# Attention prologue: norm and first projections in one block, first batch first, first halves of k and q first

## The chip, the cores and the metric

The kernel runs on one core of one Trainium2 chip. The metric is device time of one execution in microseconds (us), lower is better. Three runs of the kernel before took 2284.85, 2285.04 and 2286.21 us, median 2285.04 us. The engines named below are PE (matmuls and transposes; PEld is its weight load), DVE (vector), ACT (activations and copies), POOL, and SP, whose queue issues all DMAs here.

## The reference

Two layers in sequence; only the first operation of the first layer is touched, an attention over x of shape (2, 1024, 512) with 32 heads of 16 rows each. The kernel applies a layer norm ahead of it:

```python
q, k, v = (x @ wq), (x @ wk), (x @ wv)      # x: the normalised input; each reshaped to (b, s, 32, 16)
q, k = _apply_rotary(q, cos, sin), _apply_rotary(k, cos, sin)
scores = einsum('bqhd,bkhd->bhqk', q, k) / sqrt(16); scores = where(causal, scores, min)
out = einsum('bhqk,bkhd->bqhd', softmax(scores), v).reshape(b, s, d) @ wo
```

After it come a gated dense layer, a selective scan and a mixture of low-rank experts, in stages of their own, which the change doesn't touch.

## The kernel before

The attention stage has two blocks with a barrier between them; in a block each of the five engines has its own instruction stream, and semaphores alone order them.

**First block: the norm.** The 2048 tokens are 16 tiles of 128 (`ST` = 8 per batch), loaded as four transfers of four tiles (`TB` = 4, 1 MB each) into `probs`, seen as `xt`. For each four DVE takes mean and variance (L217, L220), ACT makes 1/sqrt (L236, L238), DVE normalises in place (L210), PE transposes each tile by four matmuls with the identity into a PSUM bank (L252, four banks in turn), and ACT copies the bank into `xnT` (L241), which holds both batches transposed. On DVE the normalisation of four tiles stands behind the statistics of the next four. SP also brings mask, rope table and a tile of ones in this block (L194 to L197). The barrier ends it.

**Second block: the attention.** Heads are worked in 8 groups of 8 heads, 4 groups per batch (`NG` = 8); `par` = 0 or 1 is the buffer of a group's k, q and weights. SP first loads the weights of two groups (L338). For each group k and q are projected in four units of 512 tokens, `units = ((1, 0), (1, 1), (0, 0), (0, 1))`, a pair of (1 for k or 0 for q, half of the batch). One unit runs through the engines by letters: `P` four matmuls on PE into one PSUM bank (L361), `a` ACT copies it to `q_raw` (L472), `b` DVE multiplies by cos and swaps neighbours (L556, L557), POOL multiplies by sin (L636), `d` DVE adds (L566), `e`, `f`, `g`, `h` split the fp32 result into three bf16 parts (L481, L574, L485, L578). Then SP sends the parts to a scratch in HBM (L298) and, once they have landed, gathers six pieces back into the rows of `k6` or `q6` (L285), which semaphores `rep[par][half]` count. SP's queue is in order: the send of the next unit stands behind the six gathers of this one. `v` projects and copies v, `t` and `w` turn it.

The order of these letters is written out by hand. For the first group, which has no other work beside it, it is

```python
PROJECT = "PPPPab" + "PPPPdaebfgh" * 3 + "PPPPdvefgh" + "twPPPPvtw"
```

and every engine walks this string, doing the letters it owns. Then the maxima of the first quad (four heads) run: PE forms k·q for 38 score tiles (L394, masks L397), DVE reduces each (L594), and splits the row maxima into three parts (L601 to L613), which SP copies into extra rows of `q6` (L308). The first maxima read only first halves and wait for `rep[0][0]`; from unit `FIRST_LATE` on they wait for `rep[0][1]`. With the maxima in place the scores (L427), exponentials (L520) and weighted sums (L441) follow, quad after quad, with the letters of the next group's projections mixed in by the strings FIRST and SECOND.

Of the kernel before, what the change touches and what calls it, by code (L numbers as in the profile page):

```python
# [23 lines left out]
B = 2  # L24
# [53 lines left out]
SECOND = "SPPSSSPSPMSMvSSMSMWSMSMSSMSMSMWMMtMwSMWMSMSMSMPMMWMMSSMWMSMSSMSMPMMPMMWMMPMSMSSMSMSMWMSWTSSWvSSStSWSwWW"  # L78
PROJECT = "PPPPab" + "PPPPdaebfgh" * 3 + "PPPPdvefgh" + "twPPPPvtw"
ORDERS = (FIRST, SECOND)  # L80
# [35 lines left out]
def from_on(count, n):  # L116

    return not isinstance(count, int) or count >= n


# [18 lines left out]
def attention_stage(nc, ctx, ps, ident_f, x, w_qkv, rope, ident, masks, att_o, att_l):  # L139


    with ExitStack() as mem:
# [39 lines left out]
        scratch = nc.dram_tensor("split_parts", (2, 3, GH, HD, S), BF16, kind="Internal").ap()  # L182
        c = semaphores(nc, ctx, "ac", "ident const cast ones ones_in")
        n = semaphores(nc, ctx, "an", "x0 x1 x2 x3 stats aggr lnv rstd xn tr ev")
# [3 lines left out]
        with nc.Block() as block:  # L188
            @block.sync
            def _(sp):  # L190
                sp.dma_start(ident_f[:], ident).then_inc(c.ident, 16)
                for g, s in enumerate((n.x0, n.x1, n.x2, n.x3)):
                    sp.dma_start(xt[:, TB * g:TB * g + TB, :], x[g].rearrange("(t p) d -> p t d", p=P)).then_inc(s, 16)
                sp.dma_start(mask_f[:], masks).then_inc(c.const, 16)  # L194
                sp.dma_start(cos_sin[:], rope).then_inc(c.const, 16)
                sp.wait_ge(c.ones, 1)
                sp.dma_start(k6[QK:QK + 3, :, :], ones3.unsqueeze(1).broadcast_to([3, 2 * GH, S])).then_inc(c.ones_in, 16)  # L197
                sp.wait_ge(c.const, 32)
                sp.wait_ge(c.ones_in, 16)

            @block.gpsimd
            def _(pool):
                pool.memset(vh[:, :, :, HD:VW], 1.0)

            @block.vector
            def _(dve):
                def normalise(g):
                    dve.wait_ge(n.rstd, g + 1)
                    for t in range(TB * g, TB * g + TB):
                        dve.tensor_scalar(xt[:, t, :], xt[:, t, :], mv[:, t, 0:1], rstd[:, t:t + 1],  # L210
                                          ALU.subtract, ALU.mult).then_inc(n.xn, 1)

                dve.memset(ones3, 1.0).then_inc(c.ones, 1)
                for g, s in enumerate((n.x0, n.x1, n.x2, n.x3)):
                    dve.wait_ge(s, 16)
                    for t in range(TB * g, TB * g + TB):
                        dve.bn_stats(st6[:, t, :], xt[:, t, :]).then_inc(n.stats, 1)  # L217
                    for t in range(TB * g, TB * g + TB):
                        dve.wait_ge(n.stats, t + 1)
                        dve.bn_aggr(mv[:, t, :], st6[:, t, :]).then_inc(n.aggr, 1)  # L220
                    if g:
                        normalise(g - 1)
                normalise(NB - 1)
                dve.wait_ge(c.ident, 16)
                dve.wait_ge(c.const, 32)
                dve.tensor_copy(ident_b[:], ident_f[:])
                dve.tensor_copy(mask_b[:], mask_f[:])

            @block.scalar
            def _(act):  # L230
                act.preload_act_table_set("natural_log_exp_and_others")
                for g in range(NB + 1):
                    if g < NB:
                        four = slice(TB * g, TB * g + TB)
                        act.wait_ge(n.aggr, TB * (g + 1))
                        act.activation(lnv[:, four], mv[:, four, 1], ACT.Ln, bias=LN_EPS).then_inc(n.lnv, 1)  # L236
                        act.wait_ge(n.lnv, g + 1)
                        act.activation(rstd[:, four], lnv[:, four], ACT.Exp, scale=-0.5).then_inc(n.rstd, 1)  # L238
                    for t in range(TB * (g - 1), TB * g) if g else ():
                        act.wait_ge(n.tr, t + 1)  # L240
                        act.activation(xnT[:, :, t * P:t * P + P],  # L241
                                       ps[:, t % 4, :].rearrange("p (c n) -> p c n", c=KC), ACT.Copy).then_inc(n.ev, 1)

            @block.tensor
            def _(pe):
                pe.wait_ge(c.ident, 16)
                for t in range(B * ST):
                    pe.wait_ge(n.xn, t + 1)
                    if t >= 4:
                        pe.wait_ge(n.ev, t - 3)  # L250
                    for k in range(KC):
                        mm = pe.transpose(ps[:, t % 4, k * P:k * P + P], xt[:, t, k * P:k * P + P], ident_f[:])  # L252
                    mm.then_inc(n.tr, 1)


        units = ((1, 0), (1, 1), (0, 0), (0, 1))
        NU = len(units)
        kept, rep, w_in = (a.kept0, a.kept1), ((a.rep00, a.rep01), (a.rep10, a.rep11)), (a.w0, a.w1)

# [13 lines left out]
        with nc.Block() as block:  # L273
            @block.sync
            def _(sp):
                def gather(Gn, par):

                    def bring(u):
                        w, tb = units[u]
                        half = slice(tb * BLK, tb * BLK + BLK)  # L280
                        sp.wait_ge(kept[tb], Gn * 32 + 16 * (u // 2 + 1))
                        if from_on(Gn, 2):
                            sp.wait_ge(a.scores, Gn * (2 * NSC) - 2 * NSC)
                        for row, part in enumerate((Q_PARTS, K_PARTS)[w]):
                            sp.dma_start((q6, k6)[w][row * HD:row * HD + HD, par * GH:par * GH + GH, half],  # L285
                                         scratch[w, part, :, :, half].rearrange("h r t -> r h t")).then_inc(rep[par][tb], 16)
                    return bring

                def split_out(Gn, par, last_too):
# [3 lines left out]
                    def send(u):  # L293
                        w, tb = units[u]
                        sp.wait_ge(a.lo, Gn * NU + u + 1)
                        if from_on(Gn, 1):
                            sp.wait_ge(rep[1 - par][tb], copied(Gn - 1, 1 - par))
                        sp.dma_start(scratch[w, :, :, :, tb * BLK:tb * BLK + BLK].rearrange("s h r t -> (h r) s t"),  # L298
                                     parts[:, tb, :, :]).then_inc(kept[tb], 16)
                        if last_too or u < NU - 1:  # L300
# [35 lines left out]

                for r in range(2):
                    sp.dma_start(w3[:, r, :, :, :], w_qkv[r]).then_inc(w_in[r], 16)  # L338
                walk(PROJECT, {"h": split_out(0, 0, True)})
# [6 lines left out]
            def _(pe):  # L346
# [110 lines left out]
                walk(PROJECT, {"P": first_chunk, "t": turn_values(0)})  # L457
                for n in range(NMAX - 1):
                    max_unit(0, 0, 0, 0)(n)
                max_turn(0)  # L460
                turn_groups(pe, quad)

            @block.scalar
            def _(act):
                def take(Gn, par):
# [9 lines left out]
                    def part1(u):  # L475
                        n = Gn * NU + u
                        act.wait_ge(a.rot, n + 1)
                        before = Gn * 2 + u // 2
                        if from_on(before, 1):
                            act.wait_ge(kept[units[u][1]], before * 16)  # L480
                        act.activation(parts[:, units[u][1], 0, :], q_rot[:], ACT.Copy).then_inc(a.hi, 1)  # L481

                    def part2(u):
                        act.wait_ge(a.rest, Gn * NU + u + 1)
                        act.activation(parts[:, units[u][1], 1, :], q_rest[:], ACT.Copy).then_inc(a.mid, 1)  # L485

# [52 lines left out]

                walk(PROJECT, take(0, 0))  # L540
                values(0, 0, 0)
# [3 lines left out]
            def _(dve):  # L545
                swap = [p ^ 1 for p in range(32)]

                def rope_and_split(Gn):
# [19 lines left out]
                    def rest(u):  # L568
                        n = Gn * NU + u
                        dve.wait_ge(a.hi, n + 1)  # L570
                        if from_on(n, 1):
                            dve.wait_ge(a.mid, n)
                            dve.wait_ge(a.lo, n)
                        dve.tensor_tensor(q_rest[:], q_rot[:], parts[:, units[u][1], 0, :], ALU.subtract).then_inc(a.rest, 1)  # L574

                    def last_part(u):
                        dve.wait_ge(a.mid, Gn * NU + u + 1)
                        dve.tensor_tensor(parts[:, units[u][1], 2, :], q_rest[:], parts[:, units[u][1], 1, :],  # L578
                                          ALU.subtract).then_inc(a.lo, 1)
# [41 lines left out]

                walk(PROJECT, rope_and_split(0))
                for n in range(NMAX - 1):
# [5 lines left out]
            def _(pool):  # L629
# [9 lines left out]
                def quad(G, r, x, follows, i):  # L639
                    if follows:  # L640
                        walk(ORDERS[x], {"b": sines(G + 1)})

                walk(PROJECT, {"b": sines(0)})
                turn_groups(pool, quad)
        clear(nc, (*a, *c, *n))

# [1261 lines left out]
```

## Time and profile before

| what | value |
|---|---|
| median of three runs | 2285.04 us |
| profiled execution, its own time | 2285.66 us |
| its span | 2283.9 us |
| PE busy, share of the span | 1931.1 us, 85% |
| DVE busy | 1692.8 us, 74% |
| ACT busy | 1169.0 us, 51% |
| POOL busy | 986.3 us, 43% |

The span is what the profiler saw from the first to the last instruction; 1.8 us of the execution lie around it. Times in rows count from the span's start. A timeline row has its start, the stretch it covers, engine, line, operation, what it writes and reads, how many instructions were merged, and in brackets how long the engine was idle before it and what ended that. SPq is SP's queue that issues DMAs; the stretch of such a row is the issuing, not the transfer. A windows row has, for each engine, busy us and the number of instructions in the stretch, then the granted TensorE clock as a share of full speed (the two levels are 1.2 and 2.4 GHz), the busy share of the DMA engines and what they moved.

### The profile page before, as it was taken

Reading aid. Unit: us, or ns where it says so; the run is one execution under the profiler, and the core shown is the slowest. Engines: PE = TensorE matmul, PEld = TensorE weight load, DVE = VectorE, ACT = ScalarE, POOL = GpSimd, SP = SyncE. Lnnn points to the kernel's source line nnn. Section 1 sums busy time; section 2 is a strip of 40 time slices with the busy share of each in tenths; the row PEclk is TensorE's granted clock in tenths of the full one; section 3 lists DMA queues with packets and bytes.
Section 4 is the critical chain, followed back from the end, with each engine's and each line's share of the span. In section 5 each row is a group of like instructions: output and inputs, shape, how many; then the busy total and the mean of one; then the engine's idle time right before and its main releaser. Section 6 shows DMA issues by size and latency. Waiting matters only on the chain. (4 is left out here: it accounts for less than half of the span.)

```text
span 2283.9 us, 29490 instructions
## 1 busy us (share of the span) xinstructions
PE 1931.1 (85%) x7500; PEld 815.3 (36%) x7500; DVE 1692.8 (74%) x2531; ACT 1169.0 (51%) x2435; POOL 986.3 (43%) x775
## 2 busy tenths in 40 slices
PE   5699999899999569857888888888898777758997
PEld 3244444344443135423333233333333222214543
DVE  5578678477677037574899989998999899963554
ACT  3166566565665423146677666666766654431111
POOL 1000000000000011120799989998999889961211
PEclk9799999999999779979999999999999898989999
DMA  4353253352350352022400040004000300013210
GB/s 153 70 89 77 51 89 72 58 89 52 58 94 7 72 148 67 5 73 75 181 29 28 19 181 21 26 28 176 28 28 23 152 16 9 9 48 146 86 67 28
DMA packets 89158, 155.66 MB, mean 68 GB/s; under 512 B 14703, under 2 KB 52335, under 8 KB 84288
## 3 DMA queue, kind: packets, MB, share of 16 engines
q1 hardware_dynamic: 89023, 154.08, 25.1%
q8 instruction: 59, 0.97, 0.2%
q14 instruction: 76, 0.61, 0.1%
HBM read 119.47 MB, written 34.08 MB: 67 GB/s over the span
## 5 line engine op out<-in xcount | busy, mean ns | idle before, releaser
L1383 POOL TENSOR_TENSOR hc<-hs,work 128x512 f32<-128x512 f32 x512 | 671.0, 1331 | 87.0 <-DVE hs L1483 78.8
L1161 PE MATMUL ps<-hc,identity 128*128 128x512 f32 x1024 | 549.0, 644 | 112.7 <-POOL hc L1383 103.0
L1326 ACT ACTIVATE ps<-dts,na 128x512 f32<-128x512 f32 x512 | 346.9, 684 | 208.1 <-DVE hs L1483 206.2
L520 ACT ACTIVATE probs<-ps 128x512 f32<-128x512 f32 (+1 forms) x608 | 316.0, 577 | 242.6 <-PE ps L430 148.4
L1161 PEld LDWEIGHTS ps<-hc,identity 128*128 128x128 f32 x1024 | 184.2, 198 | 459.9 <-POOL hc L1383 318.1
L1483 DVE TENSOR_TENSOR_SCAN hs<-ps,state,dbx 128x512 f32<-128x512 f32 x256 | 317.8, 1275 | 15.2 <-ACT ps L1326 11.4
L1483 DVE TENSOR_TENSOR_SCAN hs<-ps,dbx 128x512 f32<-128x512 f32 x256 | 305.0, 1212 | 13.4 <-ACT state L1282 5.6
L636 POOL TENSOR_TENSOR t_sin<-q_swap,cos_sin 128x512 f32<-128x512 f32 x32 | 41.6, 1300 | 615.1 <-DVE q_swap L557 615.1
L594 DVE TENSOR_REDUCE mx<-ps 128x1 f32<-128x512 f32 (+3 forms) x432 | 271.3, 666 | 34.5 <-PE ps L394 19.0
L394 PE MATMUL ps<-k,q 96*128 96x512 bf16 (+3 forms) x768 | 228.7, 340 | 18.6 <-DMA q<-split_parts 10.4
L1457 DVE TENSOR_TENSOR dbx<-ps,work 128x1024 f32<-128x1024 f32 x192 | 231.5, 1206 | 12.0 <-ACT ps L1277 12.0
L594 DVE TENSOR_REDUCE nm<-ps 128x1 f32<-128x384 f32 (+3 forms) x176 | 105.9, 640 | 162.1 <-PE ps L397 160.8
L427 PE MATMUL ps<-q,k 99*128 99x512 bf16 (+3 forms) x768 | 211.1, 329 | 15.9 <-DMA q<-m_parts 6.2
L361 PE MATMUL ps<-xnT,w 128*128 128x512 f32 (+1 forms) x384 | 202.7, 621 | 12.1 <-DMA w<-in_w_qkv 5.3
L441 PE MATMUL ps<-probs,va 128*32 128x512 f32 (+3 forms) x1536 | 160.0, 499 | 5.2 <-ACT probs L520 4.7
L1371 POOL TENSOR_TENSOR dbx<-u_sb,work 128x512 f32<-128x512 f32 x128 | 162.4, 1269 | 0.0
L394 PEld LDWEIGHTS ps<-k,q 96*128 96x128 bf16 x768 | 75.8, 100 | 173.6 <-DVE mx L594 90.5
L819 POOL TENSOR_TENSOR work<-x_sb,up 128x512 f32<-128x512 f32 x16 | 20.2, 1263 | 263.8 <-DVE up L853 263.8
L1653 PE MATMUL ps<-t_wo,t_y 128*128 128x512 f32 x256 | 114.3, 601 | 21.5 <-DMA t_y<-y_d 21.5
L1139 PE MATMUL ps<-scan_in,wzr 128*128 128x512 f32 x256 | 131.1, 607 | 0.0
L1125 PE MATMUL ps<-scan_in,wxr 128*128 128x512 f32 x256 | 116.9, 600 | 2.7 <-ACT scan_in L1343 2.7
L427 PEld LDWEIGHTS ps<-q,k 99*128 99x128 bf16 x768 | 73.0, 98 | 115.9 <-ACT probs L520 58.5
(178 smaller groups left out, 2410.8 us busy)
## 6 DMA issues: line engine op xcount, KB each, us to landing
work<-bc_d SPq DMA_DIRECT2D x32, 1024.0 KB, 10.3
split_parts<-parts SPq DMA_DIRECT2D x32, 384.0 KB, 5.4
k<-split_parts SPq DMA_DIRECT2D x96, 128.0 KB, 4.6
q<-split_parts SPq DMA_DIRECT2D x96, 128.0 KB, 4.4
wxr<-in_w_in SPq DMA_DIRECT2D x32, 256.0 KB, 2.7
wzr<-in_w_in SPq DMA_DIRECT2D x32, 256.0 KB, 2.6
y_d<-yo SPq DMA_DIRECT2D x32, 256.0 KB, 2.1
t_y<-y_d SPq DMA_DIRECT2D x4, 2048.0 KB, 10.0
```

The lines of the kernel that those rows point to most:

```text
L361: mm = pe.matmul(pr_ps, w3[:, par, w, k, :], xnT[:, k, tokens(base, tb)], start=(k == 0), stop=(k == KC - 1))
L394: mm = pe.matmul(bank[:, y * w:y * w + w], q6[0:QK, head, i * P:i * P + P], k6[0:QK, head, BLK * p:BLK * p + w], start=True, stop=not diag)
L427: mm = pe.matmul(slot[:, y * w:y * w + w], k6[:, head, j * P:j * P + P], q6[:, head, hi - w:hi], start=True, stop=not diag)
L441: mm = pe.matmul(o_ps[VW * h:VW * h + VW, lo:hi], va[:, j, VW * h:VW * h + VW], probs[:, j % 2, h, lo:hi], start=(j == 0), stop=(n in COPY ...
L520: act.activation(probs[:, j % 2, h:h + heads, hi - w:hi], st_ps[u % SLOTS][:, 0:heads * w].rearrange("p (x n) -> p x n", x=heads), ACT.Exp ...
L594: dve.tensor_reduce(out, bank[:, 0:heads * w].rearrange("p (x n) -> p x n", x=heads), AX.X, ALU.max, negate=True).then_inc(a.max_rd, 1)
L1161: pe.matmul(ps[:, PY, :], keep.ident[:], hc[:, n % HC_RING, :], start=False, stop=(n == NS - 1)).then_inc(s.ys, 1)
L1326: act.activation(ps[:, PDA + DA_SLOT[n], :], dts[:, par, :], ACT.Exp, scale=col(na, m, n)).then_inc(s.da, 1)
L1371: pool.tensor_tensor(dbx[:, n % RING, :], u_sb[:], bcb[:, n, :], ALU.mult).then_inc(s.dbp, 1)
L1383: pool.tensor_tensor(hc[:, n % HC_RING, :], hs[:, n % RING, :], bcb[:, NS + n, :], ALU.mult).then_inc(s.hc, 1)
L1457: dve.tensor_tensor(dbx[:, n % RING:n % RING + 2, :], u.unsqueeze(1).broadcast_to([P, 2, BLK]), bcb[:, n:n + 2, :], ALU.mult).then_inc(s.d ...
L1483: dve.tensor_tensor_scan(hs[:, n % RING, :], ps[:, PDA + DA_SLOT[n], :], dbx[:, n % RING, :], 0.0 if zero_start else col(state, m, n), ALU ...
```

## The change

Both blocks become one, without a barrier. SP loads the first two parts of x, then group 0's weights, the rope table and the ones, then the other two parts of x, the mask and group 1's weights. DVE, ACT and PE normalise and turn the eight tiles of the first batch, and go straight to the string PROJECT. The second batch's norm is dealt into that string as new letters: `L` (DVE statistics of four tiles, ACT their 1/sqrt), `N` (DVE normalises four tiles), `X` (PE turns four tiles with two PSUM banks in turn, ACT copies them). In all groups the units are now k first half, q first half, k second half, q second half.

```diff
-PROJECT = "PPPPab" + "PPPPdaebfgh" * 3 + "PPPPdvefgh" + "twPPPPvtw"
+PROJECT = "PPPPabL" + "PPPPdaebfghL" + "PPPPdaebfghN" + "PPPPdaebfghN" + "PPPPdvefgh" + "twPPPPvXtwX"
...
+def late_bank(t):
+
+    return t % 2
...
-        units = ((1, 0), (1, 1), (0, 0), (0, 1))
+        units = ((1, 0), (0, 0), (1, 1), (0, 1))
...
-                        sp.wait_ge(kept[tb], Gn * 32 + 16 * (u // 2 + 1))
+                        sp.wait_ge(kept[u % 2], Gn * 32 + 16 * (u // 2 + 1))
...
+                def load_x(g):
+                    sp.dma_start(xt[:, TB * g:TB * g + TB, :], x[g].rearrange("(t p) d -> p t d", p=P)).then_inc(x_in[g], 16)
+
+                sp.dma_start(ident_f[:], ident).then_inc(c.ident, 16)
+                load_x(0)
+                load_x(1)
+                sp.dma_start(w3[:, 0, :, :, :], w_qkv[0]).then_inc(w_in[0], 16)
+                sp.dma_start(cos_sin[:], rope).then_inc(c.rope, 16)
+                sp.wait_ge(c.ones, 1)
+                sp.dma_start(k6[QK:QK + 3, :, :], ones3.unsqueeze(1).broadcast_to([3, 2 * GH, S])).then_inc(c.ones_in, 16)
+                load_x(2)
+                load_x(3)
+                sp.dma_start(mask_f[:], masks).then_inc(c.mask, 16)
+                sp.dma_start(w3[:, 1, :, :, :], w_qkv[1]).then_inc(w_in[1], 16)
...
                 def first_chunk(n):
+                    if n < NU * KC and n % KC == 0:
+                        pe.wait_ge(norm.ev, TB * (units[n // KC][1] + 1))
...
+                def turn_late(n):
+                    for t in range(ST + TB * n, ST + TB * n + TB):
+                        turn_tokens(t, late_bank(t), t - 3 if t < ST + 2 else t - 1)
+
+                pe.wait_ge(c.ident, 16)
+                for t in range(ST):
+                    turn_tokens(t, t % 4, max(0, t - 3))
+                walk(PROJECT, {"P": first_chunk, "t": turn_values(0), "X": turn_late})
...
+                root(0)
+                root(1)
+                for t in range(ST):
+                    keep_turned(t, t % 4)
+                act.wait_ge(c.ones_in, 16)
+                steps = take(0, 0)
+                steps.update(L=lambda n: root(n + 2), X=keep_late)
+                walk(PROJECT, steps)
...
+                spread(0)
+                spread(1)
+                normalise(0)
+                normalise(1)
+                dve.wait_ge(c.rope, 16)
+                steps = rope_and_split(0)
+                steps.update(L=lambda n: spread(n + 2), N=lambda n: normalise(n + 2))
+                walk(PROJECT, steps)
```

`turn_tokens`, `keep_turned`, `root`, `spread` and `normalise` hold the lines of the old first block (PE L252, ACT L241, ACT L236 and L238, DVE L217 and L220, DVE L210), for one tile or one four at a time.

DVE's instructions of the norm and the first units, in the kernel before (`st` and `mv` statistics, `probs` the tokens, then the units' tiles):

```order
L217 BN_STATS st<-probs 128x6 x4
L220 BN_AGGR mv<-st 128x2 x4
L210 TENSOR_SCALAR probs<-probs,mv,rstd 128x512 x8
L226 CAST ident_b<-identity 128x128
L227 CAST mask_b<-mask_f 128x256
L188 UNCONDITIONAL_BRANCH
L544 UNCONDITIONAL_BRANCH
L556 TENSOR_TENSOR t_cos<-q_raw,cos_sin 128x512
L557 STREAM_SHUFFLE q_swap<-q_raw 128x512
L566 TENSOR_TENSOR q_rot<-t_cos,t_sin 128x512
```

The same place in the changed kernel:

```order
L628 TENSOR_SCALAR probs<-probs,mv,rstd 128x512 x8
L551 TENSOR_TENSOR t_cos<-q_raw,cos_sin 128x512
L552 STREAM_SHUFFLE q_swap<-q_raw 128x512
L620 BN_STATS st<-probs 128x6 x4
L623 BN_AGGR mv<-st 128x2 x4
L561 TENSOR_TENSOR q_rot<-t_cos,t_sin 128x512
L551 TENSOR_TENSOR t_cos<-q_raw,cos_sin 128x512
L552 STREAM_SHUFFLE q_swap<-q_raw 128x512
L569 TENSOR_TENSOR q_rest<-q_rot,parts 128x512
L573 TENSOR_TENSOR parts<-q_rest,parts 128x512
L620 BN_STATS st<-probs 128x6 x4
L623 BN_AGGR mv<-st 128x2 x4
```

The statistics of the second batch's tiles moved from ahead of the units to between the units' steps `b` and `d`, one four behind each of the first two units; the normalisations stand further down in the same way.

PE from the transposes to the end of PROJECT, before (`xnT,w` projections, `identity,vT` the turning of v):

```order
L252 MATMUL ps<-identity,probs 128x128 x64
L188 UNCONDITIONAL_BRANCH
L345 UNCONDITIONAL_BRANCH
L361 MATMUL ps<-xnT,w 128x512 x20
L370 MATMUL ps<-identity,vT 128x128 x4
L361 MATMUL ps<-xnT,w 128x512 x4
L370 MATMUL ps<-identity,vT 128x128 x4
L394 MATMUL ps<-k,q 128x128
```

And in the changed kernel:

```order
L414 MATMUL ps<-identity,probs 128x128 x32
L311 MATMUL ps<-xnT,w 128x512 x20
L320 MATMUL ps<-identity,vT 128x128 x4
L311 MATMUL ps<-xnT,w 128x512 x4
L414 MATMUL ps<-identity,probs 128x128 x16
L320 MATMUL ps<-identity,vT 128x128 x4
L414 MATMUL ps<-identity,probs 128x128 x16
L344 MATMUL ps<-k,q 128x128
```

Half of the 64 transposes moved from ahead of the projections to behind the second projection of v, just ahead of the first matmul of the maxima.

## Rows read from the trace of the kernel before

**Rows 1.** Busy time by stretch, core 0; the first line names the columns.

```profile
core 0: us, PE busy (x) PEld busy (x) DVE busy (x) ACT busy (x) POOL busy (x), PEclk, DMA share, GB/s
0.00:26.60 26.60, 11.18 (x64) 9.90 (x64) 19.30 (x51) 11.51 (x25) 2.01 (x5) 1.00 0.59 208
31.00:72.50 41.50, 27.21 (x56) 10.89 (x56) 13.88 (x24) 10.42 (x17) 6.11 (x4) 0.87 0.59 107
102.50:770.00 667.50, 642.91 (x4357) 280.98 (x4357) 453.81 (x813) 399.78 (x756) 35.51 (x28) 0.99 0.36 65
```

**Rows 2.** Timeline of the first block.

```profile
9.71 2.47 DVE L217 BATCH_NORM_STATS2 st<-probs 128x6 f32<-128x512 f32 x4 [0.29 <-DMA probs<-in_L_attn_x]
12.09 0.37 DVE L220 BATCH_NORM_AGGREGATE mv<-st 128x2 f32<-128x6 f32 x4
12.37 1.89 DVE L210 TENSOR_SCALAR probs<-probs,mv,rstd 128x512 f32<-128x512 f32 x4
12.49 0.21 ACT L236 ACTIVATE lnv<-mv 128x4 f32<-128x4 f32 x1 [2.60 <-DVE mv L220]
13.04 3.65 PE L252 MATMUL ps<-identity,probs 128*128 128x128 f32 x16 [13.04 <-DVE probs L210]
...
16.81 1.91 DVE L210 TENSOR_SCALAR probs<-probs,mv,rstd 128x512 f32<-128x512 f32 x4
...
21.87 3.86 PE L252 MATMUL ps<-identity,probs 128*128 128x128 f32 x32 [0.79 <-DVE probs L210]
```

**Rows 3.** Timeline from the barrier to the first projection.

```profile
26.86 0.82 SPq L338 DMA_DIRECT2D w<-in_w_qkv  x2
31.01 5.70 PE L361 MATMUL ps<-xnT,w 128*128 128x512 f32 x8 [5.28 <-DMA w<-in_w_qkv]
```

**Rows 4.** Timeline of the first unit through ACT, POOL and DVE.

```profile
36.74 0.60 ACT L472 ACTIVATE q_raw<-ps 128x512 f32<-128x512 f32 x1 [10.16 <-PE ps L361]
38.79 1.26 POOL L636 TENSOR_TENSOR t_sin<-q_swap,cos_sin 128x512 f32<-128x512 f32 x1 [36.24 <-DVE q_swap L557]
40.09 0.69 DVE L566 TENSOR_TENSOR q_rot<-t_cos,t_sin 128x512 f32<-128x512 f32 x1 [1.38 <-POOL t_sin L636]
41.13 0.60 ACT L472 ACTIVATE q_raw<-ps 128x512 f32<-128x512 f32 x1 [3.79 <-PE ps L361]
44.37 0.97 DVE L578 TENSOR_TENSOR parts<-q_rest,parts 128x512 bf16<-128x512 f32 x1 [0.70 <-ACT parts L485]
```

**Rows 5.** Timeline of SP's queue: the four sends, and one gather.

```profile
45.37 0.38 SPq L298 DMA_DIRECT2D split_parts<-parts  x1
50.67 0.43 SPq L298 DMA_DIRECT2D split_parts<-parts  x1
56.31 2.67 SPq L285 DMA_DIRECT2D k<-split_parts  x6
59.03 0.43 SPq L298 DMA_DIRECT2D split_parts<-parts  x1
67.68 0.43 SPq L298 DMA_DIRECT2D split_parts<-parts  x1
```

**Rows 6.** Timeline, PE: the fourth unit's projection and the second projection of v.

```profile
46.17 3.70 PE L361 MATMUL ps<-xnT,w 128*128 128x512 f32 x8 [0.69 <-ACT q_raw L472]
58.93 5.39 PE L361 MATMUL ps<-xnT,w 128*128 128x512 f32 x8 [3.33 <-ACT vh L497]
```

**Rows 7.** Timeline of the first quad's maxima and the first score.

```profile
72.52 0.29 PE L394 MATMUL ps<-k,q 96*128 96x128 bf16 x1 [6.85 <-DMA q<-split_parts]
73.59 6.22 DVE L594 TENSOR_REDUCE nm<-ps 128x4 f32<-128x512 f32 x11 [14.48 <-PE ps L397]
81.03 1.99 PE L394 MATMUL ps<-k,q 96*128 96x512 bf16 x5 [3.57 <-DMA q<-split_parts]
81.68 15.70 DVE L594 TENSOR_REDUCE mx<-ps 128x1 f32<-128x512 f32 x27 [1.86 <-PE ps L394]
102.47 0.61 PE L427 MATMUL ps<-q,k 99*128 99x512 bf16 x1 [4.43 <-DMA q<-m_parts]
```

More of the change, by code:

```diff
@@ L186, in attention_stage @@
                        "act_rd scores max max_rd m_ready m_in m_chain m_split va pv out")
[L188 to L253, printed above, removed]
@@ L454, in first_chunk, with turn_tokens @@
                 def first_chunk(n):
+                    if n < NU * KC and n % KC == 0:
+                        pe.wait_ge(norm.ev, TB * (units[n // KC][1] + 1))
                     project(0, 0, 0, n < NU * KC)(n if n < NU * KC else n - NU * KC)
-                walk(PROJECT, {"P": first_chunk, "t": turn_values(0)})
+                def turn_tokens(t, bank, read):
+                    pe.wait_ge(norm.xn, t + 1)
+                    if read:
+                        pe.wait_ge(norm.ev, read)
+                    for k in range(KC):
+                        mm = pe.transpose(ps[:, bank, k * P:k * P + P], xt[:, t, k * P:k * P + P], ident_f[:])
+                    mm.then_inc(norm.tr, 1)
+                def turn_late(n):
[5 more added lines that the diff above has]
+                walk(PROJECT, {"P": first_chunk, "t": turn_values(0), "X": turn_late})
+                pe.wait_ge(c.cast, 2)
                 for n in range(NMAX - 1):
@@ L460, in _ @@
                 max_turn(0)
+                pe.wait_ge(norm.ev, B * ST)
+                pe.wait_ge(c.ones_in, 16)
                 turn_groups(pe, quad)
@@ L538, in quad, with root, keep_turned, keep_late @@
                     walk(ORDERS[x], steps)
-                walk(PROJECT, take(0, 0))
+                def root(g):
+                    four = slice(TB * g, TB * g + TB)
+                    act.wait_ge(norm.aggr, TB * (g + 1))
+                    act.activation(lnv[:, four], mv[:, four, 1], ACT.Ln, bias=LN_EPS).then_inc(norm.lnv, 1)
+                    act.wait_ge(norm.lnv, g + 1)
+                    act.activation(rstd[:, four], lnv[:, four], ACT.Exp, scale=-0.5).then_inc(norm.rstd, 1)
+                def keep_turned(t, bank):
+                    act.wait_ge(norm.tr, t + 1)
+                    act.activation(xnT[:, :, t * P:t * P + P],
+                                   ps[:, bank, :].rearrange("p (c n) -> p c n", c=KC), ACT.Copy).then_inc(norm.ev, 1)
+                def keep_late(n):
+                    for t in range(ST + TB * n, ST + TB * n + TB):
+                        keep_turned(t, late_bank(t))
+                act.preload_act_table_set("natural_log_exp_and_others")
+                root(0)
[6 more added lines that the diff above has]
+                walk(PROJECT, steps)
+                act.wait_ge(c.vones, 1)
                 values(0, 0, 0)
```

41 lines of the change are left out of this document (29 added, 12 removed).

## The prediction, made before the changed kernel was run

> **What bounds the kernel now.** I read the table of stretches first. From 102.50 to 770.00 us, the eight groups, PE is busy 642.91 of 667.50 us at 0.99 of full clock, so that stage is bound by PE's work [rows 1]. Ahead of it lie 102 us in which no engine is full, and the change works there. I read this part on the timeline, engine by engine, asking at each start what it waited for.
>
> The norm is a chain of DVE and PE: the first transposes start at 13.04 us, when DVE has normalised the first tile; tiles 4 to 7 are normalised only from 16.81, because the statistics of the third four stand ahead of them on DVE; the last 32 transposes start at 21.87 and end at 25.73 [rows 2], and at 26.60 the block is over [rows 1]. Then all engines stand still while the weights come, issued at 26.86, and the first projection starts at 31.01 [rows 3].
>
> The projections (31.00 to 72.50) keep no engine over 66% busy [rows 1]. What sets their end is SP's queue: send at 45.37, then 50.67, 59.03, 67.68 [rows 5]. Behind the first, each step is one landing plus 2.67 us of gathers (the second send lands 56.31 − 50.67 = 5.6 us after its issue, behind the gathers of the unit before it; then 2.67 us; then the next send). The first maximum waits 6.85 us for the third unit's gather, until 72.52; the late ones wait for the fourth's, until 81.03 [rows 7]. From there DVE's 27 reductions run without a break to 97.38, and the first score follows at 102.47 [rows 7].
>
> **The start moves.** DVE now normalises tiles 4 to 7 right behind tiles 0 to 3: 12.37 + 2 × 1.89 = 16.15 instead of 18.72 us [rows 2]. PE then runs all 32 transposes of the first batch without a gap; four tiles take 3.65 us, so eight take 7.3 and end at 13.04 + 7.3 = 20.3 [rows 2]. The weights don't hold the projection: they are issued third, behind two parts of x, of which the second had landed by 9.71 [rows 2]; alone they took 31.01 − 26.86 = 4.15 us [rows 3], hence at most 13.9. The first projection starts at 20.3 instead of 31.01, **10.7 us** earlier; 32 transposes, the barrier and the wait for weights are off the path.
>
> **The first projection is also faster.** It took 5.70 us, where the fourth took 3.70 [rows 3, 6]: 2.0 us lost to the lower clock level (1.2 GHz) after PE had stood idle for 5.28 us. Now PE comes straight from transposes. Transposes alone raised the clock in the trace: the first 16 took 3.65 us (0.228 each), the 32 from 21.87 only 3.86 (0.121 each), and PE had done nothing else [rows 2]. I take it that the upper level is there by 21.87, so 1.6 us run low and cost 0.8: 4.5 us instead of 5.70, **1.2 us** gained. Step `a` of the first unit, which ended at 37.34 [rows 4], ends 11.9 us earlier, at 25.4.
>
> The Trainium skill, page "TensorE: Matmul & The Clock Gate", section Part 4 (PE-mode transpose), says the upper level doesn't engage for transposes, since they don't count as PE work in the same way. By it the first projection would still take 5.70 us and the 1.2 us would fall away. The halved time per transpose above speaks against it here.
>
> **What DVE's dealt-in work costs.** Four statistics take 2.47 + 0.37 = 2.8 us, four normalisations 1.9 [rows 2]; together 9.4 us on DVE, which was busy 13.88 of 41.50 us there [rows 1]. What matters is where they stand.
> - First unit: POOL's sin started 1.45 us after `a` ended [rows 4], when DVE was through with `b`; so the statistics run from 26.9 to 29.7, and `d` at 29.7 instead of 40.09 − 11.9 = 28.2. ACT's two small steps for 1/sqrt (0.21 us each, [rows 2]) stand ahead of the second `a`, which starts at 30.1. From there to the end of `h` it was 45.34 − 41.13 = 4.2 us [rows 4]: first send at 34.3, against 45.37 − 11.9 = 33.5. Late by 0.9.
> - Second unit: statistics to 37.1, `a` at 37.6, `h` done and send at 41.8; by the old step of 5.3 us it would go at 39.6. But its landing was bound by the gathers ahead of it in the queue (they end at 39.6 in both cases), so it still lands 5.7 us behind these, at 45.3. No further loss.
> - Third and fourth: normalisation 1.9 us, then `d`, `b`, `f`, `g`, `h` in 4.5 (0.69 + 1.4 + 0.7 + 0.6 + 0.97 and short hand-overs, [rows 4]): `h` at 48.1, when SP has just issued the gathers of the second (45.3 + 2.7); the fourth `h` at 53.6, when SP is free at 54.0 + 2.7 = 56.7. Hidden behind SP's queue, with 3 us to spare.
>
> So the fourth unit's gather lands at 81.03 − 11.9 + 0.9 = 70.0.
>
> **What PE's and ACT's moved work costs.** Eight tiles of transposes and copies now stand behind the second projection of v, and the maxima behind them. The second projection of v waits for ACT's `w`, which stands behind the fourth unit's `e` and `g`: about 53.2. PE idled before it, so I leave it at 5.39 us [rows 6]: 58.6. Then v's copy and eight tiles: transposes 8 × 0.49 (at 0.121 each) and copies 8 × 0.6 overlap in two banks; I take ACT's 8 × 0.6 plus v's two copies less what lies beside PE, 5.3 us, so that the maxima start at 63.9. Fully serial it would be 8 × (0.9 + 0.6 + 0.5 for hand-overs) = 16 us; wholly hidden it would be nothing. I am near the lower end, since the banks alternate as four banks did in the first block, where 32 transposes and their copies took 21.87 to 26.60 [rows 1, 2], 0.6 us a tile.
>
> **The sum.** The early maxima took 73.59 + 6.22 − 72.52 = 7.3 us [rows 7]: 63.9 + 7.3 = 71.2, when the late data (70.0) is there; the late 15.7 follow at once: 86.9 instead of 97.38. The stall of 1.86 us between both is gone too. **Gain 10.5 us**, limited by PE's queue and not by the gathers, which would allow 10.9. All behind it, the split of the maxima and the first score, has the same work and shifts as a whole. The profiled execution took 2285.66 us (span 2283.9), so 2275.2; it lies 0.6 above the median of the runs, so **2274.5 us**.
>
> **The new order of units in the seven later groups: nothing.** The early maxima of a group need the first halves one unit earlier than they come now; the late ones need all four units, as before. In the groups PE idles 24.6 us in 667.5 in all [rows 1], which bounds a gain there; I saw no wait for a gather among its long ones. A loss would need a unit that lands later, and the last one stays last. I take zero.
>
> **Rivals.**
> 1. *Clock up earlier.* If the transposes lose only the 2.0 us that the first projection lost [rows 3, 6], they take 32 × 0.121 + 2.0 = 5.9 instead of 7.3 us, and the projection 3.70: 2.2 us more, 2272.3. For it: PE no longer pauses among them. Against: only the stretch from 21.87 shows them fast [rows 2]. It needs PE's tail to be no longer than I say.
> 2. *Transposes don't raise the clock* (the skill's rule above): gain 10.5 − 1.2 = 9.3, 2275.7, and with the late transposes at 0.228, 8 × 4 × 0.107 = 3.4 us more of which ACT hides half, 2277.4. Against it: rows 2.
> 3. *The moved transposes become the wait* that replaces the gathers: with 4 us more (1.2 instead of 0.7 us a tile) the maxima start at 67.9, gain 6.5, 2278.5; fully serial the gain is gone, 2285.
> 4. *Gain given back*, because the maxima or the groups are held by something that I have as free: 2285.
> 5. *Slower: the third part of x comes late.* DVE takes its queue in order, so `d` of the first unit now stands behind the wait for that part, and with it every send. This part is now issued behind weights, rope table and ones. Each us that it lands after 26.9 costs one us; at 26.9 + 10.5 = 37.4 all is spent, at 43 the kernel would be at 2290.6. Against it: the stretch to 26.60 moved 208 GB/s × 26.60 us = 5.5 MB, all of x and the tables, and the new order adds only 0.8 MB of weights ahead of it; the second part had landed by 9.71 [rows 1, 2].
>
> **Chances.** Forecast (2273 to 2277) 0.55; rival 1, 0.17; rival 2, 0.07; rival 3, 0.12; rival 4, 0.05; rival 5, 0.04. About 0.2% (4.6 us) is what a measurement of this kernel can tell from no change. The first four cases are faster by more: 0.91; rival 4 is the same, 0.05; rival 5 slower, 0.04. The range 2270 to 2279.5 holds the forecast, rival 2, most of rival 1 (its lower end would need the second four tiles faster still) and most of rival 3; it leaves out rivals 4 and 5 and the ends, some 0.16.
>
> **What would show it.** In the changed profile: first projection at about 20 us and no wait for weights; 32 transposes without a gap from 13.0; first send at 34, second near 42, fourth near 57; PE's first maximum near 64 with no wait for a gather ahead of it; DVE's reductions in one run to 87; the first score near 92, and from there every row about 10.5 us earlier, the PE-bound stage as long as before. Wrong it would be if the first maximum still waited for a gather, if DVE waited for x behind the first `b`, or if the groups' stretch of 667.5 us changed by more than a microsecond or two.

## The result, and the profile after

The changed kernel took 2268.93 us (median of four runs, 2265.10 to 2275.94) against 2284.94 us (2284.69 to 2286.21): ratio 0.993, 95% interval 0.9909 to 0.9951. It is faster, as forecast, by 16.0 us instead of 10.5, and 1.1 us below the lower end of the range.

The profiled execution is the slowest of the four: 2275.94 us (span 2274.0), 9.7 us less than the profiled execution before. Its own rows come close to the forecast, so the missing 5 us have to be looked for in what other executions do, and the experiments turn on that.

The prologue in the timeline of the changed kernel, from the norm to the fourth send, chosen rows (answers [rows 2 to 6]); the columns are as before:

```profile
12.22 3.71 DVE L628 TENSOR_SCALAR probs<-probs,mv,rstd 128x512 f32<-128x512 f32 x8
12.89 6.37 PE L414 MATMUL ps<-identity,probs 128*128 128x128 f32 x32 [12.89 <-DVE probs L628]
19.09 3.60 PE L311 MATMUL ps<-xnT,w 128*128 128x512 f32 x8
22.79 0.60 ACT L442 ACTIVATE q_raw<-ps 128x512 f32<-128x512 f32 x1 [2.85 <-PE ps L311]
24.73 2.46 DVE L620 BATCH_NORM_STATS2 st<-probs 128x6 f32<-128x512 f32 x4
27.38 0.66 DVE L561 TENSOR_TENSOR q_rot<-t_cos,t_sin 128x512 f32<-128x512 f32 x1
27.85 0.58 ACT L442 ACTIVATE q_raw<-ps 128x512 f32<-128x512 f32 x1
31.07 0.98 DVE L573 TENSOR_TENSOR parts<-q_rest,parts 128x512 bf16<-128x512 f32 x1 [0.70 <-ACT parts L455]
32.08 0.38 SPq L236 DMA_DIRECT2D split_parts<-parts  x1
35.81 5.19 PE L311 MATMUL ps<-xnT,w 128*128 128x512 f32 x8 [3.57 <-ACT q_raw L442]
39.31 0.38 SPq L236 DMA_DIRECT2D split_parts<-parts  x1
...
43.62 2.67 SPq L223 DMA_DIRECT2D q<-split_parts  x6
...
46.34 0.43 SPq L236 DMA_DIRECT2D split_parts<-parts  x1
...
50.45 6.42 PE L311 MATMUL ps<-xnT,w 128*128 128x512 f32 x8 [3.71 <-ACT vh L467]
...
55.05 0.43 SPq L236 DMA_DIRECT2D split_parts<-parts  x1
```

The eight tiles are normalised in one run and turned in one run; the first projection starts at 19.09, with no wait for weights, and at the pace of a warm one (3.60 us; the first one before took 5.70). The second batch's statistics sit at 24.73, and DVE doesn't wait for x there. The sends stand at 32.1, 39.3, 46.3 and 55.1.

The end of the prologue (answers [rows 7]):

```profile
61.95 0.22 PE L344 MATMUL ps<-k,q 96*128 96x128 bf16 x1
62.62 6.13 DVE L589 TENSOR_REDUCE nm<-ps 128x4 f32<-128x512 f32 x11 [11.65 <-PE ps L347]
...
69.46 1.89 PE L344 MATMUL ps<-k,q 96*128 96x512 bf16 x5 [3.06 <-DMA q<-split_parts]
...
70.00 15.70 DVE L589 TENSOR_REDUCE mx<-ps 128x1 f32<-128x512 f32 x27 [1.25 <-PE ps L344]
...
90.88 0.58 PE L377 MATMUL ps<-q,k 99*128 99x512 bf16 x1 [4.52 <-DMA q<-m_parts]
```

The first maximum no longer waits for a gather; PE reaches it at 61.95. In this profile the late ones still do: PE waits 3.06 us, and DVE is idle for 1.25 us between the early and the late reductions. The first score stands at 90.88, 11.6 us earlier than at 102.47.

The stages behind it (answers [rows 1]), changed kernel:

```profile
90.88:757.60 666.72, 642.63 (x4357) 281.30 (x4357) 453.53 (x813) 399.88 (x756) 35.51 (x28) 0.99 0.35 65
757.60:1391.00 633.40, 503.64 (x1290) 215.34 (x1283) 463.56 (x663) 330.01 (x768) 323.77 (x252) 0.90 0.25 80
```

PE's work in the groups is the same to 0.3 us (642.63 against 642.91) and their stretch to 0.8 us (666.72 against 667.50), so the new order of units neither costs nor gains there in this pair of profiles.

### The profile page after: what moved, and what is told of

Its sections match the earlier page's. It is cut to its first block and busy times, and to the rows that moved or that the text cites. A ratio compares the mean times of both kernels' runs of the same rounds, so it can differ in the third digit from the quotient of the medians.

```text
span 2274.0 us, 29488 instructions
## 1 busy us (share of the span) xinstructions
PE 1933.4 (85%) x7500; PEld 816.8 (36%) x7500; DVE 1692.1 (74%) x2531; ACT 1168.9 (51%) x2435; POOL 987.1 (43%) x775
## 5 line engine op out<-in xcount | busy, mean ns | idle before, releaser
L344 PE MATMUL ps<-k,q 96*128 96x512 bf16 (+3 forms) x768 | 227.1, 336 | 12.4 <-DVE mx L589 7.0
```

Of the source, the lines that this page charges most:

```text
L344: mm = pe.matmul(bank[:, y * w:y * w + w], q6[0:QK, head, i * P:i * P + P], k6[0:QK, head, BLK * p:BLK * p + w], start=True, stop=not diag)
```

## The experiments

Sixteen more runs were made, repeats among them. Times are medians of the executions in brackets; "before, same job" is the median of the kernel before on the same chip beside them; "first score" is the start of the first matmul of the scores in the profile, "rest" the span from there to the end.

| run | time, us (executions) | before, same job | ratio, 95% interval | first score | rest |
|---|---|---|---|---|---|
| before, first profile | 2285.0 | | | 102.5 | 2181.4 |
| changed, first profile | 2268.93 (4) | 2284.94 | 0.9930 (0.9909 to 0.9951) | 90.9 | 2183.1 |
| again | 2269.01 (6) | 2284.78 | 0.9933 (0.9920 to 0.9946) | 88.8 | 2176.7 |
| order_only | 2285.11 (11) | 2284.78 | 1.0003 (0.9995 to 1.0012) | 101.9 | 2178.4 |
| merge_only | 2265.39 (4) | 2284.78 | 0.9912 (0.9896 to 0.9928) | 89.6 | 2174.9 |
| norm_first | 2280.22 (11) | 2284.78 | 0.9985 (0.9976 to 0.9994) | 104.4 | 2177.5 |
| before_2 | 2286.98 (1) | 2285.56 | | 104.1 | 2181.1 |
| again_2 | 2271.68 (1) | 2285.56 | | 89.7 | 2180.1 |
| norm_first_x | 2272.56 (6) | 2285.56 | 0.9943 (0.9929 to 0.9956) | 97.7 | 2174.5 |
| deal_later | 2263.20 (5) | 2285.56 | 0.9906 (0.9889 to 0.9923) | 88.3 | 2173.5 |
| warm | 2267.58 (5) | 2283.71 | 0.9929 (0.9916 to 0.9943) | 88.8 | 2173.6 |
| warm_later | 2267.55 (5) | 2283.71 | 0.9920 (0.9905 to 0.9934) | 89.0 | 2177.2 |
| again_3 | 2267.59 (5) | 2283.71 | 0.9934 (0.9920 to 0.9947) | 89.0 | 2176.7 |
| before_3 | 2282.48 (1) | 2283.71 | | 103.6 | 2177.1 |
| warm_full | 2262.88 (5) | 2281.94 | 0.9910 (0.9897 to 0.9923) | 87.6 | 2176.1 |
| merge_only_2 | 2268.97 (5) | 2281.94 | 0.9938 (0.9925 to 0.9950) | 89.8 | 2177.7 |
| deal_later_2 | 2266.75 (6) | 2281.94 | 0.9935 (0.9922 to 0.9949) | 88.5 | 2175.5 |
| again_4 | 2264.40 (5) | 2281.94 | 0.9922 (0.9909 to 0.9935) | 89.3 | 2173.2 |

**Repeats: again, again_2, again_3, again_4, before_2, before_3.** No edit.

> The changed kernel once more, unaltered, to see what varies between its executions (2265.1 to 2275.94 us so far, the only profiled one was the longest, and in it the first score came 11.6 us earlier than before). Theory A, the prologue varies: a profile of an execution near 2266 has its first score 15 to 20 us earlier than before, at 82 to 87 us. Theory B, later stages vary: the first score stands at 90.9 within 1 us in every profile, and the rest of the gain shows behind the attention, as fewer or shorter stretches of PE at the lower clock level.

> The kernel before, unaltered, a second profile. Its first score stood at 102.5 us in the first profile. Theory A2 (the prologue alone, which in the changed kernel gained 11.6 and 13.7 us in two profiles): the first score is at 102 to 105 and the rest of the kernel, first score to end, takes 2181.4 us as in the first profile, within 1.5. Theory B (later stages vary in every kernel, by where the clock falls): the rest differs from 2181.4 by 2 us or more, with another total at the lower clock level than the 275 us of the first profile.

> The changed kernel, unaltered, a third profile. First score at 90.9 and 88.8 in the two so far, the rest 2183.1 and 2176.7 us. Theory A2: first score 88 to 91, rest within 2177 to 2183. Theory B': the changed kernel's rest is shorter than that of the kernel before by 3 us or more in most executions; then the rest is again 2178 or less.

> The changed kernel unaltered, fourth profile, for the comparison with warm on the same chip: 2269 within 1.5, first score 88.8 to 90.9. If deal_later's and merge_only's lower times (2263.2, 2265.4) came from chip or job and not from their order of work, this run falls to 2266 or less.

> The kernel before, unaltered, third profile. First score 102.5 and 104.1 in two, by how the clock fell among the transposes; expected 102 to 104.5, with the rest from first score to end at 2178 to 2182.

> The changed kernel unaltered, beside the two: 2267 to 2271, first score 88.8 to 90.9, the rest 2176 to 2183.

Both theories hold in part, and neither as I had put it; again_4 came out below what I expected, in time and rest. The prologue varies, but within 2.1 us: first score at 88.8 to 90.9 in five profiles of the changed kernel (mean 89.5) and at 102.5, 104.1 and 103.6 in three of the kernel before (mean 103.4). So its gain is **13.9 us** on the mean, and the first profile of before, on which the forecast stood, was the shortest of three. The rest varies more, by 10 us in the changed kernel and 4 us in the one before (means 2178.0 and 2179.9), so the 1.9 us between the means aren't shown to be an effect.

The first profile of the changed kernel, shown above, was the longest of the five in both parts, and one wait in it isn't typical. In the other four DVE goes from the early reductions to the late ones without idling, as forecast: the fourth gather, for which PE still waits 1.6 and 1.7 us in two of them, doesn't hold DVE up. The profile of again_4:

```profile
62.34 6.14 DVE L589 TENSOR_REDUCE nm<-ps 128x4 f32<-128x512 f32 x11 [11.59 <-PE ps L347]
68.39 15.69 DVE L589 TENSOR_REDUCE mx<-ps 128x1 f32<-128x512 f32 x27
```

Why the first profile of before was short shows in the timeline of before_2 (compare [rows 2, 3]):

```profile
13.10 3.31 PE L252 MATMUL ps<-identity,probs 128*128 128x128 f32 x16 [13.10 <-DVE probs L210]
17.47 2.03 PE L252 MATMUL ps<-identity,probs 128*128 128x128 f32 x16 [1.06 <-DVE probs L210]
21.93 5.40 PE L252 MATMUL ps<-identity,probs 128*128 128x128 f32 x32 [2.43 <-DVE probs L210]
32.41 5.67 PE L361 MATMUL ps<-xnT,w 128*128 128x512 f32 x8 [5.07 <-DMA w<-in_w_qkv]
```

Here the upper level comes earlier (the second 16 in 2.03 us), PE then waits 2.43 us for DVE, and the lower level follows within the last 32 transposes (granted clock 1.00 from 21.93 to 22.70, then 0.51 to 26.10): 5.40 us instead of 3.86, and the first projection is 1.4 us later. before_3 has the same picture. The other course is no rarity: in order_only, whose prologue is the old one up to the maxima, the transposes took 3.65, 3.68 and 3.86 us as in the first profile, and its first score stands at 101.9. With it in the mean, the kernel before stands at 103.0 and the gain is 13.5 us. In the changed kernel the 32 transposes have no gap; the profile of again:

```profile
12.99 5.49 PE L414 MATMUL ps<-identity,probs 128*128 128x128 f32 x32 [12.99 <-DVE probs L628]
18.31 3.60 PE L311 MATMUL ps<-xnT,w 128*128 128x512 f32 x8
```

In all five profiles they took 5.5 to 6.4 us and the first projection 3.60.

A longer rest goes with a lower granted clock behind the attention. The two stretches shown above are of the changed kernel's first profile (rest 2183.1); here are the same instructions in again_4 (rest 2173.2):

```profile
89.30:753.50 664.20, 641.18 (x4357) 280.63 (x4357) 453.67 (x813) 400.05 (x756) 35.50 (x28) 0.99 0.35 65
753.50:1382.30 628.80, 493.75 (x1286) 211.16 (x1283) 463.51 (x663) 330.24 (x768) 323.56 (x252) 0.92 0.25 80
```

In the second line DVE, ACT and POOL are busy as long as before to 0.3 us; PE needs 493.75 us at 0.92 instead of 503.64 at 0.90, and the stretch is 4.6 us shorter. Of the 9.9 us between the two profiles, 2.8 lie in the last stretch (883.0 us at 0.94 against 880.2 at 0.95) and 2.5 in the groups, where both show 0.99. The groups do this in either kernel: from the first score to the end of the last score matmul they took 673.5, 673.2 and 671.1 us in the three profiles of before and 672.7, 672.9, 670.3, 672.9 and 670.0 in the five of the changed kernel. So the limit of a microsecond or two that the prediction set for them is finer than one profile can tell.

**order_only.** The kernel before with the new units alone.

```diff
-        units = ((1, 0), (1, 1), (0, 0), (0, 1))
+        units = ((1, 0), (0, 0), (1, 1), (0, 1))
...
-                        sp.wait_ge(kept[tb], Gn * 32 + 16 * (u // 2 + 1))
+                        sp.wait_ge(kept[u % 2], Gn * 32 + 16 * (u // 2 + 1))
```

> The kernel before, with only the new order of units (k and q first halves first). My theory: early maxima start 8 us earlier (64 instead of 72.5), but the late ones still wait for the fourth gather at 81.0, so the first score stays at 102.5 and the time at 2285, within 1 us. Theory C, the order is worth something in the seven later groups: 4 to 6 us faster, about 2280.

No difference: 1.0003 (0.9995 to 1.0012). The early maxima start at 65.5, and PE then waits 10.5 us for the fourth gather:

```profile
65.48 0.22 PE L394 MATMUL ps<-k,q 96*128 96x128 bf16 x1
...
80.47 2.00 PE L394 MATMUL ps<-k,q 96*128 96x512 bf16 x5 [10.54 <-DMA q<-split_parts]
```

**merge_only, merge_only_2.** The changed kernel with the old units.

```diff
-        units = ((1, 0), (0, 0), (1, 1), (0, 1))
+        units = ((1, 0), (1, 1), (0, 0), (0, 1))
```

> The changed kernel with the old order of units. My theory: the third gather lands near 60, PE reaches the maxima at 62, so nothing waits for it and the time is that of the changed kernel, within 1 us of its median in the same job. Theory C, the order matters: slower than the changed kernel by 3 us or more, and a wait for a gather ahead of the first maximum.

> merge_only unaltered again. If its 2265.4 was its own (the old order of units is better), it repeats: 3 us or more below the changed kernel of this job. If it was where the lower clock level fell in those four runs, it comes within 2 us of it, and its profile from first score to end moves away from 2174.9, towards the 2176.7 to 2183.1 of the changed kernel.

The first run came 3.6 us below again, the second 4.6 us above again_4, with first scores at 89.6 and 89.8; the 1 us that I expected was missed both times, in opposite directions. The old order is neither better nor worse that one could tell: medians of four to six executions of one kernel lay 4.6 us apart here (again, again_4). So the order of units is worth nothing in the kernel before, by order_only, and nothing that shows in the changed one.

**norm_first, norm_first_x.** One block and early weights, but both batches normalised and turned ahead of the projections (the old PROJECT); norm_first_x also changes SP's order.

```diff
-PROJECT = "PPPPabL" + "PPPPdaebfghL" + "PPPPdaebfghN" + "PPPPdaebfghN" + "PPPPdvefgh" + "twPPPPvXtwX"
+PROJECT = "PPPPab" + "PPPPdaebfgh" * 3 + "PPPPdvefgh" + "twPPPPvtw"
...
-                for t in range(ST):
+                for t in range(B * ST):
                     turn_tokens(t, t % 4, max(0, t - 3))
```

and in norm_first_x alone

```diff
-                load_x(0)
-                load_x(1)
+                for g in range(NB):
+                    load_x(g)
...
+                sp.dma_start(mask_f[:], masks).then_inc(c.mask, 16)
                 sp.wait_ge(c.ones, 1)
                 sp.dma_start(k6[QK:QK + 3, :, :], ones3.unsqueeze(1).broadcast_to([3, 2 * GH, S])).then_inc(c.ones_in, 16)
-                load_x(2)
-                load_x(3)
-                sp.dma_start(mask_f[:], masks).then_inc(c.mask, 16)
```

> The changed kernel without dealing the second batch's norm into the projections: both batches normalised and turned first, in the old order, but in one block without a barrier and with the weights loaded early. My theory: first projection at 25.7 instead of 31.0 and at the upper clock level (2.0 us), no late DVE work, first score 7.3 us earlier than before, 2277.7. The rival, that only the barrier and the weights count and the dealing gives nothing, has it within 1 us of the changed kernel.

> norm_first with the transfers in another order: all four parts of x first, then weights, rope table, mask, ones. In norm_first DVE waited 7.1 us for the third part of x, which landed at 21.06 instead of 14.16. My theory (rival 5 of the prediction is real as a mechanism): the wait goes, first projection at 25.6 and at the upper level, first score 7.4 us earlier than before, 2277.4. Rival: the weights now come late instead, first projection at 28 or later, and the time stays at norm_first's 2280.

My expectation of norm_first fell by a wait that I had not seen. Its timeline:

```profile
21.06 2.47 DVE L620 BATCH_NORM_STATS2 st<-probs 128x6 f32<-128x512 f32 x4 [7.10 <-DMA probs<-in_L_attn_x]
...
24.30 3.68 PE L414 MATMUL ps<-identity,probs 128*128 128x128 f32 x16 [8.03 <-DVE probs L628]
...
34.40 3.60 PE L311 MATMUL ps<-xnT,w 128*128 128x512 f32 x8
```

With weights, rope table and ones ahead of it, the third part of x lands at 21.06; with all of x first it has landed by 12.4, and DVE starts on it at 14.23 (the 14.16 in the expectation is DVE's start in the kernel before, not the landing). That is the mechanism of rival 5, at a price of 7 us. The changed kernel issues its loads in the same order, and that part lands at 21.2 us there; it costs nothing only because DVE comes to it at 24.73, 3.5 us after. Without the wait (norm_first_x) the first projection starts at 27.21 and the first score stands at 97.7, 5.7 us ahead of before's mean, and not the 7.4 expected: the last 32 transposes took 5.44 us, because the lower level followed a pause of PE there as in before_2. By first scores, then, some 6 of the 13.9 us are barrier, weights and warm projection, and 8 are the second batch taken off the path. That split rests on one profile, and the times don't bear it out: norm_first_x is 13.0 us faster than before in its job, where the changed kernel gains 16.2 us over its jobs, which leaves some 3 us for the dealing. Both times are better than their first scores explain, norm_first's by 5.6 us (its first score is later than before's mean, and it is still 4.6 us faster; its profiled execution was 3.5 us above its median) and norm_first_x's by 7.3; no run settles this.

**deal_later, deal_later_2.** Each dealt-in piece one unit later.

```diff
-PROJECT = "PPPPabL" + "PPPPdaebfghL" + "PPPPdaebfghN" + "PPPPdaebfghN" + "PPPPdvefgh" + "twPPPPvXtwX"
+PROJECT = "PPPPab" + "PPPPdaebfghL" + "PPPPdaebfghL" + "PPPPdaebfghN" + "PPPPdvefghN" + "twPPPPvXtwX"
```

> The changed kernel with each dealt-in piece of the second batch's norm one unit later (statistics behind the second and third unit, normalisations behind the fourth's splits), so that nothing stands between b and d of the first unit. My theory: first send 0.7 us earlier, and through SP's queue first score 0.7 us earlier relative to the first projection; time within 1 us of the changed kernel. Rival (DVE's dealt-in work is what sets the prologue): first score 3 us or more earlier.

> deal_later unaltered again. Its first score was 0.5 to 2.6 us earlier than the changed kernel's; if only that is its own, it lies 1 to 2 us below the changed kernel here; if it repeats 2263.2, 4 us or more.

The first send followed the first `a` 0.6 us sooner than in the changed kernel (0.7 expected). First scores stand at 88.3 and 88.5, 1.1 us ahead of the changed kernel's mean, but not all of that is the dealing: counted from the first projection they come at 70.2 us, against 70.4 to 70.5 in four profiles of the changed kernel and 71.8 in its first. The first median, 5.8 us below again's, didn't repeat: beside again_4 it lay 2.4 us above. DVE's dealt-in work is not what sets the prologue.

**warm, warm_later, warm_full.** Extra transposes of the identity on PE ahead of the first tile (44, or 70 in warm_full; warm_later is deal_later with 44).

```diff
                 pe.wait_ge(c.ident, 16)
+                for _ in range(70):
+                    pe.transpose(ps[:, 7, 0:P], ident_f[:], ident_f[:])
```

> The changed kernel with 44 extra transposes of the identity on PE, into a bank that nothing reads, from the identity's landing until the first tile is normalised (about 3 to 13 us). The clock term: the first eight tiles took 6.37, 5.49 and 6.42 us in three profiles of the changed kernel; if they find the upper level they are paced by DVE (0.47 us a tile) and end near 17.1, so the first projection starts there instead of at 18.3 to 19.2, and first score and time are 1.2 to 2 us earlier than the changed kernel's in the same job. Rival (the clock of the transposes doesn't count, or transposes don't raise it): same times within 0.5 us, transposes at 0.2 us each.

> deal_later with the same 44 extra transposes, the candidate for the fastest: 1.2 to 2 us below deal_later's 2263.2, 2261 to 2262; by the rival equal to deal_later.

> warm with 70 extra transposes of the identity instead of 44, so that PE works from the identity's landing to about 12.5 us and idles less than 1 us before the first tile. Clock term: the 32 transposes then take about 4 us, paced by DVE's 0.47 us a tile, instead of 5.4 to 6.4, the first projection starts at 17.0 to 17.3, and first score is 1 to 2 us earlier than the changed kernel's in the same job. Rival (the lower pace of the first transposes isn't the clock): 5.4 us or more as before.

warm and warm_later don't test what they were made for: PE ended its extra work at 9.7, idled 3.1 us, and fell to the lower level again within the tiles (5.40 us, first score 88.8). The timeline of warm, PE, and its stretches while the tiles are turned (columns as in [rows 1]):

```profile
2.70 7.00 PE L423 MATMUL ps<-identity 128*128 128x128 f32 x44 [2.70 <-DMA identity<-in_ident]
12.78 5.40 PE L414 MATMUL ps<-identity,probs 128*128 128x128 f32 x32 [3.08 <-DVE probs L630]
...
12.78:13.60 0.82, 0.82 (x7) 0.78 (x8) 0.82 (x3) 0.12 (x1) 0.00 (x0) 1.00 1.13 285
13.60:17.00 3.40, 3.40 (x18) 3.36 (x17) 2.32 (x6) 2.63 (x5) 0.00 (x0) 0.50 1.08 104
17.00:18.02 1.02, 1.02 (x12) 1.02 (x10) 0.00 (x0) 0.90 (x3) 0.00 (x0) 0.98 0.91 133
```

And of warm_full, where PE works until 13.17 and goes on to the tiles without a pause:

```profile
2.71 10.46 PE L423 MATMUL ps<-identity 128*128 128x128 f32 x70 [2.71 <-DMA identity<-in_ident]
13.00 3.67 PE L414 MATMUL ps<-identity,probs 128*128 128x128 f32 x32
16.51 3.60 PE L311 MATMUL ps<-xnT,w 128*128 128x512 f32 x8
...
13.00:16.50 3.50, 3.50 (x34) 3.46 (x33) 2.96 (x7) 2.86 (x6) 0.00 (x0) 1.00 1.09 150
```

In warm_full the same 32 transposes take 3.67 us, the first projection starts at 16.51 and the first score stands at 87.6, the earliest of all. The granted clock says the same as the pace: 18 transposes in 3.40 us at 0.50 in warm, 34 matmuls in 3.50 us at 1.00 in warm_full. So the pace of the first transposes is the clock, and transposes alone bring the upper level. Its median of 2262.88 us is the lowest of its job (again_4 2264.40), and below both kernels; the runs overlap (2258.9 to 2265.5 and 2262.1 to 2268.9), so against the changed kernel only the first score is shown.

## Why the prediction was wrong

All executions together, the changed kernel took 2267.6 us (21 in five jobs, 2262.1 to 2275.9) and the one before 2284.7 (60): 17 us, or 16.2 us when each job is compared by itself (13.9 to 17.5, weighted by executions). Of that 13.9 lie ahead of the first score, where 10.5 were forecast. The missing 3.4 us can be placed on the means of the profiles: 2.3 are the clock term, 0.9 the baseline and 0.2 the chain from the first `a` to the late maxima.

- **The mis-sized step is "The first projection is also faster", the clock term**, together with the pace of the transposes ahead of it. I had the transposes at 7.3 us, all low, and the first projection at 4.5; measured were 5.5 to 6.4 (mean 6.0) and 3.60. Step `a` of the first unit ended at 22.6 to 23.5 in five profiles, 23.1 on the mean, not at 25.4: 2.3 us. That is rival 1 (17% in my chances), to its size of 2.2; its time of 2272.3 still came out too high, by what the next point and the last one say. I took the pace of the first 16 transposes for that of all 32, though before they stood in two stretches with a pause between, and now in one. warm_full shows that this pace is the clock.
- **The baseline was a favourable profile.** 102.5 against 103.4 on the mean of three: 0.9 us (0.5 if order_only is counted in), again by the clock among the transposes. I took the profile's distance from the median (0.6) as all that it could be off.
- **"What DVE's dealt-in work costs" held.** First send: `a` to send took 8.03 us before [rows 4, 5] and 8.69 after, 0.66 late (0.9 forecast). From `a` to the landing of the fourth gather the chain lost 2.4 us in the first profile (13.95 gained at `a`, 11.57 at the late maxima), its last send and last gather having taken 0.7 and 0.4 us longer; but on the mean of five profiles against three it lost 0.7. What I missed is PE's 3.57 us of idle ahead of the fourth unit's projection, since the third unit's `a` stands behind ACT's small steps for 1/sqrt, and these behind DVE's statistics; PE fell to the lower level there (5.19 us). In the first profile it was hidden behind SP's queue, as the third and fourth sends show.
- **"What PE's and ACT's moved work costs" was right.** Eight tiles behind the second projection of v ended at 61.95 (63.9 forecast), with everything 2 us earlier. PE's and DVE's queues were the limit, as forecast, in four of five profiles; only in the first did the fourth gather hold DVE up, by 1.25 us.
- **The groups: nothing, as forecast** (666.72 us against 667.50, order_only 1.0003), within the 3 us by which they vary in either kernel.
- **The rest.** 2 to 3 us of the gain lie behind the first score, which the prediction put at nothing ("shifts as a whole"). The five and three profiles have 1.9 us there, within a spread of 10. All twelve profiles with the new prologue and the dealt-in norm have a mean rest of 2176.5, the four with the old prologue (order_only with them) 2179.5: 3.0 us. In part the rest goes with the granted clock behind the attention, as shown; why the changed kernel should meet a better clock on average, and whether it does, stays open.

Rival 2, the rule of the Trainium skill (page "TensorE: Matmul & The Clock Gate", section Part 4 (PE-mode transpose)) that transposes don't engage the upper level, is refuted for this kernel by warm_full, where PE had done nothing but transposes of 128x128 fp32. Rivals 3 and 4 did not occur. Rival 5 did not occur here, but stood 3.5 us away.

## What to carry to other kernels

A serial prologue is worth attacking even where it is 4% of the time: dropping the barrier, loading weights early and splitting the input, so that the first half goes through while the second half's preparation is dealt into idle slots, brought the first score 14 us forward. By first scores the split is the larger part (8 of 14), by times the smaller (some 3 of 16), so its share isn't settled. Before such a sum is made, look at PE's clock in that stretch in more than one profile: one profile of a stretch with pauses shows one of several courses, here 2 us apart. Whoever moves transfers ahead of others should check the first reader of what is moved back: the same order of loads was free in one kernel and cost 7 us in its neighbour.

## What the runs showed of the hardware

The same instructions, from first score to end, took 2173.2 to 2183.1 us in five profiles of one kernel. At the start of a trace the column of the granted clock can't be relied on: in the changed kernel's first profile it reads 1.00 up to 19.09 us, while the transposes there take 0.2 us each at first and 0.1 at the end. There only durations tell. In warm the column agrees with them from 13.60 to 17.00 (0.50, with transposes of 0.2 us). Behind a pause of PE of 2.43 us (before_2) or 3.08 us (warm) the next transposes still came at 0.1 us each, and under 1 us later the lower level followed; behind pauses of 1.06 us (before_2) and 0.75 us (norm_first_x) sixteen transposes ran at the upper level throughout, in 2.03 and 2.02 us.
